# Three register loads of an expert tile, moved to the head of the tile's part

## What was changed

The loads of `e` and `slot` for tile s and of the slot for tile s - 1 are now the first instructions of TensorE's part. They stood ahead of the gate product and ahead of the down product.

```diff
             def part(s, it):
+                if inside(it, s):
+                    e = at_tile(tile_expert_i, it, s, E - 1)
+                    slot = at_tile(tile_slot_i, it, s, SLOTS - 1)
+                if inside(it, s - 1):
+                    slot_down = at_tile(tile_slot_i, it, s - 1, SLOTS - 1)
                 if inside(it, s + 1):
                     wait_dma(pe, gathered, it, s + 1)
                     wait_n(pe, xT_ready, it, s)
...
                 if inside(it, s):
-                    e = at_tile(tile_expert_i, it, s, E - 1)
-                    slot = at_tile(tile_slot_i, it, s, SLOTS - 1)
                     pe.wait_ge(experts_ready, e + 1)
                     wait_n(pe, xT_ready, it, s)
...
                 if inside(it, s - 1):
-                    slot = at_tile(tile_slot_i, it, s - 1, SLOTS - 1)
                     wait_n(pe, hT_ready, it, s - 1)
                     wait_n(pe, summed, it, s - 2)
                     last = product(d_ps[:, 0:D],
                                    [(hT[:, (s - 1) % 2, 0, k, :], hT[:, (s - 1) % 2, 1, k, :]) for k in range(HC)],
-                                   slot, [DOWN + k * D for k in range(HC)], D)
+                                   slot_down, [DOWN + k * D for k in range(HC)], D)
```

## The computation

```python
router_logits = jnp.einsum('sbh,eh->sbe', hidden_states, router_w)
routing_indices = jnp.argmax(router_logits, axis=-1)
out = jnp.zeros_like(hidden_states)
for e in range(E):
    mask = (routing_indices == e)[..., None]
    xe = jnp.where(mask, hidden_states, 0.0)
    g = jnp.einsum('sbh,ih->sbi', xe, gate_w[e])
    u = jnp.einsum('sbh,ih->sbi', xe, up_w[e])
    ye = jnp.einsum('sbi,hi->sbh', jax.nn.silu(g) * u, down_w[e])
    out = out + jnp.where(mask, ye, 0.0)
...
x = _layernorm(x + _L0_ffn_ref(x, ...), axis=-1)
```

## The kernel as it stood

| quantity | before |
|---|---|
| time, median of 3 runs | 1374.28 us (1371.84 to 1378.5) |
| time of the profiled execution | 1372.81 us |
| span of its profile | 1371.1 us |
| TensorE busy | 1232.7 us (90%) |
| VectorE busy | 1036.5 us (76%) |
| ScalarE busy | 755.4 us (55%) |
| GpSimd busy | 754.6 us (55%) |

### Its profile

The page is one execution under the profiler, slowest core; times in us unless marked ns, Lnnn a source line. Parts: engine busy times, 40 slices in busy tenths (PEclk is TensorE's granted clock), DMA queues, the critical chain, the costliest instruction groups (busy, mean ns, idle before and its releaser), DMA issues. The chain is left out here.

```text
span 1371.1 us, 30061 instructions
## 1 busy us (share of the span) xinstructions
PE 1232.7 (90%) x9183; PEld 889.0 (65%) x9184; DVE 1036.5 (76%) x3237; ACT 755.4 (55%) x1572; POOL 754.6 (55%) x1234
## 2 busy tenths in 40 slices
PE   5999999999878999999999999999863999889996
PEld 4777777777655455555555455544343989889996
DVE  4788888888857788888888878787534667667776
ACT  3676666666645677777777677777610222222221
POOL 4676666666898758584858484851201223223332
PEclk8999989889979999999999999999965999999999
DMA  1011011102202333343433334334339234441110
GB/s 62 18 60 49 3 49 48 32 21 64 72 3 95 123 115 130 116 137 124 136 115 124 121 106 155 100 106 131 102 108 414 100 137 159 160 155 36 34 32 17
DMA packets 65710, 132.63 MB, mean 97 GB/s; under 512 B 5837, under 2 KB 27471, under 8 KB 65584
## 3 DMA queue, kind: packets, MB, share of 16 engines
q1 hardware_dynamic: 61840, 121.73, 25.6%
q0 software_dynamic: 3744, 9.31, 2.2%
HBM read 81.74 MB, written 49.15 MB: 95 GB/s over the span
## 5 line engine op out<-in xcount | busy, mean ns | idle before, releaser
L700 ACT ACTIVATE probs<-att_s 128x512 f32<-128x512 f32 (+2 forms) x768 | 394.4, 556 | 127.9 <-PE att_s L609 92.3
L801 DVE TENSOR_REDUCE row_max<-att_s 128x1 f32<-128x512 f32 x512 | 333.4, 684 | 86.3 <-PE att_s L585 83.8
L585 PE MATMUL att_s<-kp,qp 64*128 64x512 f32 x512 | 219.1, 480 | 9.7 <-DVE row_max L801 8.3
L609 PE MATMUL att_s<-qp,kp 64*128 64x512 f32 x512 | 205.9, 468 | 11.9 <-DMA qp<-less_rows 7.3
L641 PE MATMUL att_po<-probs,vx 128*17 128x512 f32 (+2 forms) x2048 | 190.0, 473 | 9.5 <-POOL probs L903 9.5
L808 DVE CUSTOM_DVE_ANT_0 att_s<-att_s,band 128x192 f32<-128x192 f32 x512 | 169.0, 383 | 36.7 <-PE att_s L591 36.5
L609 PEld LDWEIGHTS att_s<-qp,kp 64*128 64x128 f32 x512 | 83.9, 190 | 110.7 <-ACT probs L700 59.7
L899 POOL TENSOR_SCALAR_AFFINE_SELECT probs<-probs 128x256 f32<-128x256 f32 x256 | 107.2, 419 | 74.7 <-ACT probs L700 74.2
L1421 POOL DMA_INDIRECT moe_xg<-x_dram,moe_now x39 | 41.1, 1055 | 166.6 <-DVE moe_y L1343 163.4
L916 POOL CAST part_both<-part_raw 128x544 fp32r<-128x544 f32 x64 | 41.7, 651 | 159.6 <-DMA part_raw<-in_experts 128.4
L903 POOL TENSOR_SCALAR_AFFINE_SELECT probs<-probs 128x256 f32<-128x256 f32 x256 | 109.1, 426 | 17.5
(11 more groups left out here) (198 smaller groups left out, 3245.4 us busy)
## 6 DMA issues: line engine op xcount, KB each, us to landing
experts_split<-part_both SPq DMA_DIRECT2D x64, 544.0 KB, 3.4
moe_w<-experts_split SPq DMA_DIRECT2D x16, 1408.0 KB, 11.4
part_raw<-in_experts SPq DMA_DIRECT2D x64, 272.0 KB, 3.7
moe_w<-experts_split SPq DMA_DIRECT2D x8, 1536.0 KB, 15.2
x_dram<-y SPq DMA_DIRECT2D x16, 512.0 KB, 2.9
kv_raw<-in_xT SPq DMA_DIRECT2D x8, 512.0 KB, 4.9
qp<-less_rows SPq DMA_DIRECT2D x256, 4.0 KB
y<-in_x SPq DMA_DIRECT2D x8, 512.0 KB, 4.0
```

Source lines behind the costliest of these rows:

```text
L585: last = pe.matmul(out, qp[mine, pair, j * P:(j + 1) * P], kp[mine, pair, :], start=True, stop=True, tile_position=(mine.start, 0))
L609: last = pe.matmul(out, kp[mine, pair, j * P:(j + 1) * P], qp[mine, pair, :], start=True, stop=True, tile_position=(mine.start, 0))
L700: act.activation(out, in_, ACT.Exp, scale=SCALE).then_inc(probs_ready[kind], 1)
L801: dve.reduce_max(row_max[:, g % 2, c, j:j + 1], s1[:, i % 2, :], axis=AX.X)\
```

## Timing with the edit

Run time went down by 1.2%.

| quantity | before | after |
|---|---|---|
| time, median of 4 runs each | 1375.74 us (1371.84 to 1378.5) | 1363.49 us (1353.58 to 1365.06) |
| ratio, 95% interval | | 0.9882 [0.9849, 0.9915] |
| time of the profiled execution | 1372.81 us | 1365.06 us |
| span of its profile | 1371.1 us | 1363.3 us |
| expert tiles, first transposes to the end | 319.5 us | 305.9 us |

The changed kernel is faster by 1.2%. The last row is the end of the span less the start of the first transposes of gathered rows (1051.64 us before, 1057.48 us after). The stage gains 13.6 us. In this pair of profiles the tiles began 5.8 us later, though no line of the work ahead of them changed; in the eight profiles of this study they began anywhere from 1048.7 to 1065.5 us, so the stage is the better measure of the change, and the runs that of the gain.

The account below looks back on a forecast made before the run. The prediction took TensorE to set the pace in the expert stage. From 1374.3 us it took 8.8 us of idle time ahead of the gate product and added 11.2 us of reappearing gaps: 1376.7 us, range 1364.5 to 1386 us.

Parts of the forecast that it names:

- the three outcomes: Whole kernel's time: faster by over 0.5% at chance 0.28, within 0.5% at 0.42, slower by over 0.5% at 0.30.
- Only the 8.8 us stand where the change acts.: Expert stage, TensorE ahead of the gate product: 14 waits, 8.8 us idle, all expected to go.
- Fourteen waits: Ahead of the gate product: two gaps in each of the loop's seven turns, none in unrolled tiles, which also load.
- The releaser named for those waits: Ahead of the gate product: DVE is named, but the transposed tile needed was ready one part earlier.
- the time is only moved: Ahead of the transposes: down products cover no more, so a gap reappears, some 0.4 us in 28 loop tiles, 11.2 us.
- The third load cost nothing visible: Behind the up products, its place before the change: the third load had no visible cost there.
- The rival: At the head: eight transposes, 0.88 us, cover the loads, all 14 gaps close, 1365.5 us; faster by over 0.5% had 0.28.

## Review

### Why the prediction was wrong

The main cause of the gain: before the change, the loads of `e` and `slot` stood behind TensorE's waits for the gathered rows and for h (the hidden values that VectorE makes), and TensorE's instruction stream, which runs ahead of the array, had to stop there until h came. Moving them ahead of these waits made the way from the transposes of h to the gate product 18.9 us shorter in sum over the stage; the third load, moved to the head beside them, cost some 10 us of that again. With only these two loads moved ahead of those waits the kernel took 1354.91 us, 0.9864 [0.9822, 0.9906] of the time before; with them moved ahead of the hidden transposes, but still behind the wait for h, it took 1397.28 us, 1.0196 [1.0151, 1.0242].

Forecast were 1376.7 us, with no change as the likeliest of the three outcomes; measured were 1363.49 us, faster by 1.2%.

- **"Only the 8.8 us stand where the change acts."** The prediction took 8.8 us of idle time ahead of the gate product as all that the change could gain. This step failed, and it carried the sum. The window from which it was read began at 1130 us, while the tiles begin at 1051.64 us; over the whole stage the gate product waits 13.3 us (12.3 + 1.0). And idle time is counted from modelled ends of matmuls: by starts, the way from the hidden transposes to the gate product fell from 40.95 to 22.06 us, 18.9 us. The term was less than half its size.
- **Fourteen waits are two in each turn of the loop, so the tiles that are written out have none.** Wrong: two of the fourteen, 0.41 us at 1328.37 us and 0.49 us at 1342.92 us, stand in tiles that are written out, and so does one ahead of the window, 0.38 us at 1079.09 us.
- **The releaser named for those waits, VectorE's transposed tile, is not believable.** Right. In the changed kernel that wait is gone while the transposed tile is made the same way.
- **"If loads hold up the instruction stream, the time is only moved": a gap reappears ahead of the first transposes, 11.2 us.** The size was near: from the start of the down product to the hidden transposes it took 10.4 us more in sum (9.0 ahead of the transposes of gathered rows, 1.4 behind their start). Its reason failed, that the products at the head cover no more than the transposes did: the place decides not by how long the products beside it are, but by which waits stand ahead. At the head the stream is ahead of the array, and two loads cost nothing there (85.38 us from down products to transposes with two loads at the head, 85.43 before). The 10 us come from the third load beside the two: with all three there, the transposes started 0.24 to 0.86 us behind the last step of the down product in 29 of 36 parts, where a step takes 0.12 us.
- **The third load cost nothing visible in its old place, behind the up products.** Right, and leaving it there gave the shortest stage, 295.5 us against 305.9 us for the whole change.
- **The rival, loads slow only where their value is used at once, 1365.5 us.** It came nearest in time and named the wrong reason: with six transposes between load and use, but behind the wait for h, the time rose by 2%. That it came near is luck: it set 8.8 us of gain against no loss, where 18.9 and 10.4 us were measured.

With the terms as measured the stage gains 18.9 - 10.4 = 8.5 us; the other 5.1 us of its 13.6 are the first gate product, no longer held by loads that stand behind the first gathers (1.4 us), and more products at a lower clock in the profile before (3.7 us), which one pair of profiles cannot credit to the change.

### What to carry to other kernels

TensorE's instruction stream ran ahead of the array here, by 1.5 us in one of the tiles shown, and a register load is done in that stream: put it ahead of the first wait of its stage, not merely far from its use, and no more of them in one place than that lead hides (here two, not three). When the releaser named for an idle time makes no sense, look in the trace at what the stream itself did, and at what ended just before it went on. Sum a gap over the whole stage and by starts before pricing it.

### What the runs showed of the hardware

A register load on TensorE's queue takes 0.30 us and, with the register work around it, 0.65 to 0.8 us from one load to the next (1238.37 to 1239.14 us before), while a step of the down product takes 0.12 us: the 1.7 us from the first of two loads to the gate product are worth fourteen such steps. The stream was far ahead of the array at times: in the kernel before it had passed the first transposes' wait and stood at h while the array still had 1.5 us of down products to do (1236.83 to 1238.37 us).

TensorE's clock fell after some waits for gathered rows. The view of busy time by stretch of the kernel before, behind a wait of 2.79 us that ended at 1220.72 us, with another 0.74 us idle ahead of the gate product at 1222.71 us; columns are the stretch, its us, busy us of the five engines, granted clock, DMA share and GB/s:

```profile
1216.00:1220.70 4.70, 1.94 (x17) 1.74 (x15) 1.90 (x5) 0.00 (x0) 1.25 (x2) 1.00 1.01 349
1220.70:1222.70 2.00, 1.25 (x8) 0.86 (x8) 0.86 (x2) 1.26 (x3) 1.22 (x2) 0.70 1.02 424
1222.70:1226.40 3.70, 3.69 (x13) 3.69 (x14) 3.14 (x17) 0.00 (x0) 0.00 (x0) 0.50 0.77 316
1226.40:1228.40 2.00, 2.00 (x8) 2.00 (x8) 0.27 (x1) 0.76 (x1) 0.00 (x0) 0.52 0.02 6
```

The granted clock stood at 0.50, the level of 1.2 GHz, for most of 6 us, and the twelve gate products took 3.68 us instead of 2.01. The changed kernel, same view, behind a wait of 2.04 us that ended at 1218.29 us and one of 2.44 us that ended at 1103.19 us:

```profile
1218.30:1221.00 2.70, 2.70 (x20) 2.70 (x21) 1.60 (x4) 1.26 (x3) 1.70 (x4) 1.00 1.02 422
1221.00:1225.00 4.00, 4.00 (x30) 4.00 (x30) 3.44 (x16) 0.76 (x1) 0.00 (x0) 1.00 0.58 238
1103.20:1107.60 4.40, 4.40 (x20) 4.40 (x21) 2.60 (x10) 1.25 (x3) 1.40 (x3) 0.61 1.02 412
```

Behind one wait the clock held, behind the other it did not. The length of the wait alone does not decide it: in the profile of two loads at the head with h made earlier, the granted clock held at 1.00 behind waits of 3.04 and 3.11 us (1113.41 and 1232.78 us) and stood at 0.62 behind one of 2.44 us (1152.04 us). The Trainium skill, page "TensorE: Matmul & The Clock Gate", Part 1, describes a gate that halves the clock of an idle array; the 0.50 behind the wait of 2.79 us agrees with it.
